# Feed-forward stage and second attention of a gated decoder in one block, with two query projections ahead of the last row tile's transposes

## The chip, the cores and the metric

The kernel runs on 1 core of a Trainium2 chip. The metric is the device time of one execution in microseconds; the time of a kernel is the median of its runs. In this text PE is the matrix engine (TensorE), ACT ScalarE, DVE VectorE, POOL GpSimd, SP the engine that issues the DMAs.

## The reference

A decoder of two layers works on 16 sequences of 64 rows and width 512, 1,024 rows in all. Layer 0 is a windowed cross attention and a feed-forward step with low-rank corrections; layer 1 is a cross attention of 32 query heads on 8 key heads, and a small mixture of low-rank experts. What matters here is the middle:

```python
# x: 16 x 64 x 512, after layer 0's attention
x = x + tanh(g_ffn[0]) * ffn(layernorm(x))            # x @ kernel + bias + (x @ A_b) @ B_b, one A, B for each pair of sequences
h = layernorm(x)
q = rope(h @ wq)                                      # 512 x 4096: 32 heads of 128
k = rope(ctx @ wk); v = ctx @ wv                      # 8 heads of 128, computed earlier
w = softmax(where(mask, q k^T / sqrt(128), -1e9))
x = x + tanh(g_xattn[1]) * ((w v) @ wo)
x = x + tanh(g_ffn[1]) * experts(layernorm(x))        # top 2 of 4
```

## The kernel before

The 1,024 rows are 8 tiles of 128 rows (`PAIRS`), each with two sequences; the width is 4 chunks of 128 (`KT`). The kernel is three blocks, one after the other. Each block gives every engine a list of instructions of its own; engines meet within a block by semaphores only, and at a block's end all of them meet before any goes on.

Block 1 is layer 0's attention. It also makes the keys and values of layer 1 and stores them in DRAM.

Block 2 (`layer_0_ffn`) goes over the tiles. For tile p, PE transposes the normalised rows (`transpose`, line 926), multiplies them in `base` (lines 934 and 943, plain float32) and adds the low-rank part in `lora` (line 958). DVE adds the result to x and normalises again (`update`, lines 889 to 895, writing `f_xn2`); PE transposes that (`again(p)`, line 953), ACT copies its rounded part to `xTh` (`high(p)`, line 861) and DVE the remainder to `xTl` (`low(p)`, line 900). The block's last steps on PE are, in order: `lora(7)`, three waits, the first query projection `att.q_tile(..., 0, ...)` of line 988, and `again(7)`. ACT ends with `high(7)`, DVE with `low(7)`. SP issues the loads of the next stage (`att.load_first`) and then waits at the end of the block.

A query projection (`q_tile`, by `three_passes`, line 87) makes one head of 128 for 512 rows, half of the rows: 12 matmuls (4 chunks, 3 products of high and low parts) of 128x512. Projections 0 to 3 read the columns of row tiles 0 to 3, projections 4 to 7 those of tiles 4 to 7. So projections 0 to 3 need nothing of tile 7.

Block 3 (`layer_1_attention`) treats 8 groups of 4 heads, 8 projections each (`QT`). Group 0's projections come first, the others beside the attention of the group before. Each projection i then passes through a loop of three engines: ACT copies the two halves of the bank crosswise to `qsw` (`swap`, line 1305, two copies), POOL multiplies `qsw` by the sines (`sine`, line 1407), DVE multiplies the bank by the cosines (`cosine`, line 1461) and adds the two (`rotate`, line 1473). Buffers and banks are two deep: `swap(i)` waits for `rotate(i-2)` (line 1303), projection i for `cosine(i-2)`. DVE's list is hand-ordered: cosine(0), cosine(1), rotate(0), cosine(2), rotate(1), and so on. Ahead of it DVE turns the mask into limits (lines 1453 and 1455). PE's list is projections 1 to 7, then `group(0)`: scores (line 1651), limited by DVE (line 1490) and so on.

Banks: the matrix engine writes to 8 banks. `ffn.eff_ps` (two) and `att.a_ps[0]` live through both blocks; projections use `a_ps[0]` and `eff_ps[1]` in turn, `again` uses `eff_ps[0]`. Block 2 has five more (`t1_ps`, `ax_ps`, `axT_ps`, `out_ps` of two), block 3 five others (`s_ps` of two, `o_ps` of two, `m_ps`).

Of the kernel before, what the change touches and what calls it, by code (L numbers as in the profile page):

```python
# [14 lines left out]

# [5 lines left out]
F32 = mybir.dt.float32  # L21
# [776 lines left out]
def layer_0_ffn(nc, a, x_all, ident, gates, xTh, xTl, ffn, att):  # L798
    with ExitStack() as ctx:  # L799
        al = Pool(nc, ctx, "f")  # L800
        kern, a_all, b_all, xn, norm1 = ffn.kern, ffn.a_all, ffn.b_all, ffn.xn, ffn.norm1
        xn2 = al.sb("xn2", [P, D])
        norm2 = RowNorm(al, "norm2")
        xnT = al.sb("xnT", [P, KT, P])
        ax = al.sb("ax", [P, 2 * RANK])
        axT = al.sb("axT", [INNER, P])

        t1_ps = al.ps("t1_ps", [P, KT, P])
        ax_ps = al.ps("ax_ps", [P, 2 * RANK])
        axT_ps = al.ps("axT_ps", [2 * RANK, P])  # L810
        out_ps = al.ps("out_ps", [P, 2, D])
        t2_ps = ffn.eff_ps[0][:].rearrange("p (k n) -> p k n", k=KT)
        s = {n: al.sem(n) for n in (
            "t1", "t1_ev", "ax", "ax_ev", "axT", "axT_ev", "base", "out",
            "x2", "t2", "hi", "lo", "ones")}
        block = ctx.enter_context(nc.Block())

        @block.sync
        def _(sp):
            att.load_first(sp, a)  # L820

        @block.gpsimd
        def _(pool):
            pool.memset(axT[2 * RANK:INNER, :], 1.0).then_inc(s["ones"], 1)
            pool.wait_ge(s["ones"], 1)
            norm2.start(pool)

            def tile(p, more=True):
                if more:
                    norm1.root(pool, p + 2)  # L830
                norm2.root(pool, p)

            for p in range(KT + 1):
                tile(p)
                if p:
                    att.wq_low(pool, 0, [p - 1])
            with pool.Fori(KT + 1, PAIRS - 2) as p:
                tile(p)
            tile(PAIRS - 2, False)
            tile(PAIRS - 1, False)  # L840

        @block.scalar
        def _(act):

            def transposed(p):
                act.wait_ge(s["t1"], p + 1)
                after(act, s["base"], p)
                act.activation(xnT[:], t1_ps[:], ACT.Copy).then_inc(s["t1_ev"], 1)

            def middle(p):  # L850

                act.wait_ge(s["ax"], p + 1)
                after(act, s["axT"], p)
                act.activation(ax[:], ax_ps[:], ACT.Copy).then_inc(s["ax_ev"], 1)
                act.wait_ge(s["axT"], p + 1)
                after(act, s["out"], p)
                act.activation(axT[0:2 * RANK, :], axT_ps[:], ACT.Copy).then_inc(s["axT_ev"], 1)

            def high(p):
                act.wait_ge(s["t2"], p + 1)  # L860
                act.activation(xTh[:, :, ds(p * P, P)], t2_ps, ACT.Copy).then_inc(s["hi"], 1)

            transposed(0)
            ffn.keep_b(act, 0)
            middle(0)
            transposed(1)
            ffn.keep_b(act, 1)
            middle(1)
            high(0)
            transposed(2)  # L870
            att.wq_high(act, 0)
            with act.Fori(2, PAIRS - 1) as p:
                middle(p)
                high(p - 1)
                transposed(p + 1)
            middle(PAIRS - 1)
            high(PAIRS - 2)
            high(PAIRS - 1)

        @block.vector  # L880
        def _(dve):
            def apply1(p):

                after(dve, s["t1"], p)
                norm1.apply(dve, xn[:], tile_of(x_all, p), p)

            def update(p):

                xp = tile_of(x_all, p)
                dve.wait_ge(s["out"], p + 1)  # L890
                dve.scalar_tensor_tensor(xp, tile_of(out_ps, p % 2), gates[:, 2:3], xp, ALU.mult, ALU.add).then_inc(s["x2"], 1)
                dve.wait_ge(s["x2"], p + 1)
                norm2.moments_of(dve, xp, p)
                after(dve, s["t2"], p)
                norm2.apply(dve, xn2[:], xp, p)

            def low(p):
                dve.wait_ge(s["hi"], p + 1)
                cols = ds(p * P, P)
                dve.tensor_tensor(xTl[:, :, cols], t2_ps, xTh[:, :, cols].bitcast(F32), ALU.subtract)\  # L900
                    .then_inc(s["lo"], 1)

            def tile(p, more=True, before=True):
                if more:
                    norm1.moments_of(dve, tile_of(x_all, p + 2), p + 2)
# [8 lines left out]
            with dve.Fori(1, PAIRS - 2) as p:  # L914
                tile(p)
# [902 lines left out]
```

## Time and profile before

| | us |
|---|---|
| median of 3 runs | 808.99 (807.88 to 809.95) |
| the profiled execution, whole | 809.58 |
| its span, first to last instruction | 807.8 |
| PE busy | 753.6 (93%) |
| DVE busy | 564.4 (70%) |
| ACT busy | 355.3 (44%) |
| POOL busy | 320.5 (40%) |
| block 1, block 2, block 3 in the span | 0 to 241, 241 to 302.6, 302.6 to 807.8 |

PE is busy nearly everywhere, so a stretch in which it is idle or at its lower clock stands out. The page's 40 slices are too coarse for the place that the change touches; the windows and the order of instructions between 290 and 340 us show it. Times in the rows are microseconds from the start of the span.

### The profile page before, as it was taken

How to read it: one execution, taken by the hardware profiler on the slowest of the kernel's cores; microseconds unless marked ns; L12 is line 12 of the kernel's file. 1: busy time of each engine (PE TensorE's matmuls, PEld its weight loads, DVE VectorE, ACT ScalarE, POOL GpSimd, SP SyncE). 2: the span in 40 equal slices, each digit the busy share in tenths (PEclk: the TensorE clock that was granted, in tenths of full speed). 3: DMA queues.
4: the chain of work that ended last, by engine and by line, in shares of the span. 5: the costliest groups of instructions: out<-in, count | busy, mean ns of one | idle time of the engine just before them, and what ended most of it. 6: DMA issues, size and time to landing. Idle time of an engine off the chain costs nothing.

```text
span 807.8 us, 16284 instructions
## 1 busy us (share of the span) xinstructions
PE 753.6 (93%) x6156; PEld 572.5 (71%) x6156; DVE 564.4 (70%) x916; ACT 355.3 (44%) x652; POOL 320.5 (40%) x251
## 2 busy tenths in 40 slices
PE   5899999999999989789999999899899999999896
PEld 3687777777875557667777777677677677677684
DVE  4898789878944755864964864955955946946866
ACT  5566665757544223344244343433343433433322
POOL 2745754476451313451432433424423423423012
PEclk9899999999999998999999999999999999999999
DMA  8432201220047010210310310310401301200002
GB/s 302 148 119 79 75 27 54 78 78 26 28 132 185 0 53 21 80 52 1 106 52 1 104 52 0 117 39 15 141 0 35 121 0 30 74 0 27 1 1 105
DMA packets 35410, 51.63 MB, mean 64 GB/s; under 512 B 5675, under 2 KB 17963, under 8 KB 35379
## 3 DMA queue, kind: packets, MB, share of 16 engines
q1 hardware_dynamic: 35235, 50.93, 19.7%
q8 instruction: 19, 0.31, 0.2%
q10 hardware_dynamic: 144, 0.29, 0.1%
q14 instruction: 12, 0.10, 0.0%
HBM read 40.73 MB, written 10.49 MB: 63 GB/s over the span
## 4 chain that ended last, share of the span: by engine, by line
PE 38%; DVE 14%; issue 5%; ACT 3%; POOL 1%; DVEq 0%; ACTq 0%; POOLq 0%
PE ffn_eff_ps L87 15%; PE att_a_ps L87 15%; PE g_o_ps L1661 4%; DVE ffn_kern L1490 3%; DVE g_smax L1498 2%; ACT ffn_b_all L1305 2%; DVE ffn_kern L1500 2%; PE g_s_ps L1681 2%; DVE ffn_lora L1473 2%; DVE all_x_all L1525 1%; DVE g_ssum L1504 1%; DVE ffn_kern L1508 1%; PE g_m_ps L1159 1%; DVE ffn_b_all L1461 1%; POOL g_wol L1413 1%
## 5 line engine op out<-in xcount | busy, mean ns | idle before, releaser
L1407 POOL TENSOR_TENSOR ffn_b_all<-ffn_b_all,att_sinq 128x512 f32<-128x512 f32 x64 | 82.3, 1291 | 212.1 <-ACT ffn_b_all L1305 212.1
L1330 ACT ACTIVATE g_oh<-g_o_ps 128x512 fp32r<-128x512 f32 x56 | 30.4, 595 | 102.7 <-PE g_o_ps L1661 102.6
L1473 DVE TENSOR_TENSOR ffn_lora<-ffn_b_all 128x512 f32<-128x512 f32 x64 | 58.1, 908 | 17.1 <-POOL ffn_b_all L1407 16.8
L1413 POOL TENSOR_TENSOR g_wol<-att_wo_land,g_woh 128x512 fp32r<-128x512 f32 x28 | 41.1, 1499 | 60.9 <-ACT g_woh L1311 60.9
L432 POOL TENSOR_TENSOR ffn_b_all<-ffn_b_all,a_srec 128x1504 f32<-128x1504 f32 x16 | 43.5, 2718 | 51.4 <-DVE a_srec L494 51.4
L87 PE MATMUL att_a_ps<-att_xTh,att_wql 128*128 128x512 f32 x128 | 52.1, 407 | 11.9 <-DVE ffn_b_all L1461 9.5
L1316 ACT ACTIVATE ffn_kern<-ffn_kern 128x512 f32<-128x512 f32 x32 | 20.2, 633 | 87.7 <-DVE ffn_kern L1500 87.7
L1305 ACT ACTIVATE ffn_b_all<-ffn_eff_ps 64x512 f32<-64x512 f32 x64 | 37.9, 592 | 43.1 <-PE ffn_eff_ps L87 36.1
L1305 ACT ACTIVATE ffn_b_all<-att_a_ps 64x512 f32<-64x512 f32 x64 | 37.9, 592 | 42.1 <-PE att_a_ps L87 31.4
L87 PE MATMUL ffn_eff_ps<-att_xTh,att_wql 128*128 128x512 f32 x128 | 53.8, 420 | 2.6 <-PEq L799 1.7
L1461 DVE TENSOR_TENSOR ffn_b_all<-ffn_eff_ps,att_cosq 128x512 f32<-128x512 f32 x32 | 22.1, 689 | 46.2 <-ACT ffn_b_all L1305 46.2
L1519 DVE TENSOR_TENSOR g_ol<-g_o_ps,g_oh 128x512 fp32r<-128x512 f32 x56 | 36.1, 687 | 24.5 <-ACT g_oh L1330 24.5
L87 PE MATMUL ffn_eff_ps<-att_xTh,att_wqh 128*128 128x512 f32 x128 | 51.0, 399 | 0.0
L87 PE MATMUL ffn_eff_ps<-att_xTl,att_wqh 128*128 128x512 f32 x128 | 51.0, 398 | 0.0
L87 PE MATMUL att_a_ps<-att_xTl,att_wqh 128*128 128x512 f32 x128 | 50.2, 392 | 0.0
L87 PE MATMUL att_a_ps<-att_xTh,att_wqh 128*128 128x512 f32 x128 | 50.1, 391 | 0.0
L1525 DVE SCALAR_TENSOR_TENSOR all_x_all<-att_a_ps,all_small,all_x_all 128x512 f32<-128x512 f32 x32 | 23.9, 747 | 31.6 <-PE att_a_ps L87 31.6
L87 PE MATMUL ffn_eff_ps<-g_woh,g_ol 128*128 128x512 f32 x112 | 44.3, 396 | 1.8 <-POOL g_wol L1413 1.8
L87 PE MATMUL att_a_ps<-g_woh,g_ol 128*128 128x512 f32 x112 | 45.0, 402 | 0.6 <-DVE ffn_b_all L1461 0.6
L1651 PE MATMUL g_s_ps<-att_kT,ffn_lora 128*64 128x64 f32 x1024 | 34.8, 229 | 10.6 <-DVE ffn_kern L1490 10.6
L87 PE MATMUL ffn_eff_ps<-g_woh,g_oh 128*128 128x512 f32 x112 | 44.3, 396 | 0.0
L87 PE MATMUL att_a_ps<-g_woh,g_oh 128*128 128x512 f32 x112 | 44.3, 395 | 0.0
(220 smaller groups left out, 2005.3 us busy)
## 6 DMA issues: line engine op xcount, KB each, us to landing
att_wq_land<-in_wq SPq DMA_DIRECT2D x8, 1024.0 KB, 6.0
att_wo_land<-in_wo SPq DMA_DIRECT2D x8, 1024.0 KB, 5.2
k_scratch<-ffn_kern SPq DMA_DIRECT2D x8, 512.0 KB, 2.6
v_scratch<-a_vrow SPq DMA_DIRECT2D x8, 512.0 KB, 3.3
att_kT<-k_scratch SPq DMA_DIRECT2D x8, 512.0 KB, 4.0
att_vr<-v_scratch SPq DMA_DIRECT2D x8, 512.0 KB, 3.4
a_ctx_t<-in_ctx SPq DMA_DIRECT2D x8, 256.0 KB, 3.1
a_land<-in_wk SPq DMA_DIRECT2D x8, 256.0 KB, 3.3
```

Of the source, the lines that this page charges most:

```text
L87: last = pe.matmul(out, w, m, start=(k == 0 and n == 0), stop=(k == k_steps - 1 and n == 2))
L432: pool.tensor_tensor(taps, taps, rows, ALU.mult).then_inc(s["norm"], 1)
L1305: act.activation(qsw[h:h + 64, i % 2], bank("q", i, first)[64 - h:128 - h, :], ACT.Copy)\
L1330: act.activation(oh[:, :, :, b], o_ps[b][:], ACT.Copy).then_inc(s["ohi"], 2)
L1407: pool.tensor_tensor(t, t, sinq[:].rearrange("p (o q) -> p o q", o=1).broadcast_to([P, D // SEQ, SEQ]), ALU.mult).then_inc(s["qsin"], 1)
L1413: pool.tensor_tensor(low[:, h], wo_land[:, h], high[:, h].bitcast(F32), ALU.subtract)\
L1461: dve.tensor_tensor(qcos[:, i % 2].rearrange(per_seq, q=SEQ), bank("q", i, first)[:].rearrange(per_seq, q=SEQ), cosq[:].rearrange("p (o q) ...
L1473: dve.tensor_tensor(qT[:, half * 8:half * 8 + 8, h, :], qcos[:, i % 2].rearrange(per_seq, q=SEQ), qsw[:, i % 2].rearrange(per_seq, q=SEQ), ...
L1519: dve.tensor_tensor(ol[:, :, :, b], o_ps[b][:], oh[:, :, :, b].bitcast(F32), ALU.subtract).then_inc(s["olo"], 2)
L1525: dve.scalar_tensor_tensor(x_all[:, t], bank("out", t)[:], gates[:, 1:2], x_all[:, t], ALU.mult, ALU.add).then_inc(s["x"], 1)
L1651: last = pe.matmul(s_ps[c % 2][side * SEQ:side * SEQ + SEQ, col:col + SEQ], qT[:, n, 2 * h + side, :], kT[:, n * SEQ:n * SEQ + SEQ], start ...
L1661: last = pe.matmul(o_ps[b][:, t % 2].rearrange("p h q -> p (h q)"), vr[r, t, :], PT[r, t, :], start=True, stop=True)
```

## The change

Blocks 2 and 3 become one block. `layer_0_ffn` no longer opens a block: it returns its five lists as functions, and block 3 calls them first on each engine (`feed.sync`, `feed.gpsimd` and so on). Its buffers stay allocated beside those of the attention, and its five banks are handed on: `out_ps` becomes `s_ps`, `t1_ps` and `ax_ps` become `o_ps`, `axT_ps` becomes `m_ps`. For that `ax_ps` and `axT_ps` are given a whole bank each.

The order at the seam changes on three engines. PE: projections 0 and 1, then `again(7)`, then projections 2 to 7, with a wait for tiles 4 to 7 ahead of projection 4. ACT: `high(7)` moves behind `swap(0)`. DVE: `low(7)` moves behind `cosine(0)`, the two instructions on the mask (now `limits`) behind `rotate(0)`. SP goes from `load_first` straight to the loads of the experts.

```diff
-def layer_0_ffn(nc, a, x_all, ident, gates, xTh, xTl, ffn, att):
-    with ExitStack() as ctx:
-        al = Pool(nc, ctx, "f")
...
-        t1_ps = al.ps("t1_ps", [P, KT, P])
-        ax_ps = al.ps("ax_ps", [P, 2 * RANK])
-        axT_ps = al.ps("axT_ps", [2 * RANK, P])
-        out_ps = al.ps("out_ps", [P, 2, D])
...
-        block = ctx.enter_context(nc.Block())
...
-            high(act, PAIRS - 1)
...
-            low(PAIRS - 1)
...
-            lora(PAIRS - 1)
-
-            pe.wait_ge(att.s["wq_lo"], KT)
-            pe.wait_ge(s["hi"], HALF)
-            pe.wait_ge(s["lo"], HALF)
-            att.q_tile(pe, att.a_ps[0][:], 0, xTh, xTl)
-            again(PAIRS - 1)
+def layer_0_ffn(al, a, x_all, ident, gates, xTh, xTl, ffn, att):
...
+    t1_bank, ax_bank, axT_bank = (al.ps(n, [P, D]) for n in ("t1_ps", "ax_ps", "axT_ps"))
+    t1_ps = t1_bank[:].rearrange("p (k n) -> p k n", k=KT)
+    ax_ps, axT_ps = ax_bank[:, 0:2 * RANK], axT_bank[0:2 * RANK, 0:P]
+    out_ps = al.ps("out_ps", [P, 2, D])
...
+    def ready(pe, tiles):
+        pe.wait_ge(s["hi"], tiles)
+        pe.wait_ge(s["lo"], tiles)
...
+    banks = [out_ps[:, 0], out_ps[:, 1], t1_bank[:], ax_bank[:], axT_bank[:]]
+    return FeedForward(sync, gpsimd, scalar, vector, tensor, ready, again, high, low, banks)
@@ layer_1_attention @@
-        s_ps = [al.ps("s_ps0", [P, D]), al.ps("s_ps1", [P, D])]
-        o_ps = [al.ps(f"o_ps{b}", [P, 2, GH, SEQ]) for b in range(2)]
+        feed = layer_0_ffn(Pool(nc, ctx, "f"), a, x_all, ident, gates, xTh, xTl, ffn, att)
+        s_ps = feed.banks[0:2]
+        o_ps = [bank.rearrange("p (t h q) -> p t h q", t=2, h=GH) for bank in feed.banks[2:4]]
...
+            feed.sync(sp)
             experts.load(sp, a)
...
+            feed.scalar(act)
             for i in range(QT):
                 swap(0, i, first=True)
+                if i == 0:
+                    feed.high(act, PAIRS - 1)
...
+            feed.gpsimd(pool)
             pool.wait_ge(s["tab_in"], 32)
...
-            dve.wait_ge(s["tab_in"], 32)
-            dve.wait_ge(s["mask_in"], 32)
...
...
+            feed.vector(dve)
+            dve.wait_ge(s["tab_in"], 32)
             for i in range(QT + 1):
                 if i < QT:
                     cosine(0, i, first=True)
+                if i == 0:
+                    feed.low(dve, PAIRS - 1)
                 if i:
                     rotate(0, i - 1)
+                if i == 1:
+                    limits()
...
-            for i in range(1, QT):
+            feed.tensor(pe)
+            feed.ready(pe, HALF)
+            for i in range(2):
+                project_q(0, i, first=True)
+            feed.again(pe, PAIRS - 1)
+            for i in range(2, QT):
+                if i == GH:
+                    feed.ready(pe, PAIRS)
                 project_q(0, i, first=True)
```

## Rows read from the trace of the kernel before

**Rows 1.** Page, busy time: engine, us busy (share of the span), instructions
```profile
PE 753.6 (93%) x6156; PEld 572.5 (71%) x6156; DVE 564.4 (70%) x916; ACT 355.3 (44%) x652; POOL 320.5 (40%) x251
```

**Rows 2.** Windows: stretch, length, busy us by engine, granted clock, DMA share, GB/s
```profile
245.00:290.00 45.00, 44.72 (x186) 24.14 (x185) 27.89 (x78) 14.12 (x34) 10.96 (x15) 1.00 0.34 91
...
296.10:299.50 3.40, 3.35 (x14) 2.26 (x12) 2.37 (x7) 0.37 (x1) 0.42 (x1) 1.00 0.00 0
299.50:302.60 3.10, 0.66 (x4) 0.42 (x4) 1.24 (x2) 0.60 (x1) 0.12 (x1) 0.91 0.00 0
302.60:306.00 3.40, 3.33 (x8) 2.69 (x9) 2.08 (x3) 1.19 (x2) 1.29 (x1) 0.50 0.46 121
...
311.00:320.00 9.00, 8.81 (x39) 6.76 (x38) 5.00 (x7) 3.55 (x6) 3.49 (x3) 1.00 0.00 1
...
330.00:340.00 10.00, 6.96 (x80) 6.30 (x81) 9.83 (x19) 2.14 (x4) 6.27 (x5) 0.83 0.24 67
```

**Rows 3.** Instructions of line 799, the end of block 2: duration ns min/median/max, start
```profile
L799 DVEq DRAIN  x1: 725/725/725, 301.7 to 301.7; - x1
```

**Rows 4.** Order of time, PE: start, us, instruction [idle before, releaser]
```profile
297.01 0.40 PE L87 MATMUL att_a_ps<-att_xTh,att_wqh 128*128 128x512 f32 x1
...
299.06 0.39 PE L87 MATMUL att_a_ps<-att_xTh,att_wqh 128*128 128x512 f32 x1
300.33 0.66 PE L953 MATMUL ffn_eff_ps<-all_small,f_xn 128*128 128x128 f32 x4 [0.89 <-DVE f_xn L142]
302.67 0.76 PE L87 MATMUL ffn_eff_ps<-att_xTh,att_wql 128*128 128x512 f32 x1 [1.68 <-PEq L799]
...
307.50 0.63 PE L87 MATMUL ffn_eff_ps<-att_xTh,att_wqh 128*128 128x512 f32 x1
```

**Rows 5.** Order of time, ACT, from tile 7's copy to the fourth swap
```profile
301.03 0.60 ACT L861 ACTIVATE att_xTh<-ffn_eff_ps 128x512 fp32r<-128x512 f32 x1 [4.55 <-PE ffn_eff_ps L953]
302.64 1.21 ACT L1305 ACTIVATE ffn_b_all<-att_a_ps 64x512 f32<-64x512 f32 x2 [1.02 <-PEq L799]
308.16 1.21 ACT L1305 ACTIVATE ffn_b_all<-ffn_eff_ps 64x512 f32<-64x512 f32 x2 [4.31 <-PE ffn_eff_ps L87]
311.37 1.21 ACT L1305 ACTIVATE ffn_b_all<-att_a_ps 64x512 f32<-64x512 f32 x2 [2.01 <-DVE ffn_lora L1473]
314.59 1.21 ACT L1305 ACTIVATE ffn_b_all<-ffn_eff_ps 64x512 f32<-64x512 f32 x2 [2.01 <-DVE ffn_lora L1473]
```

**Rows 6.** Order of time, DVE, same stretch
```profile
299.73 0.55 DVE L142 TENSOR_SCALAR f_xn<-all_x_all,f_norm_moments,f_norm_rstd 128x512 f32<-128x512 f32 x1 [0.73 <-POOL f_norm_rstd L138]
301.65 0.69 DVE L900 TENSOR_TENSOR att_xTl<-ffn_eff_ps,att_xTh 128x512 fp32r<-128x512 f32 x1 [1.38 <-ACT att_xTh L861]
302.74 0.69 DVE L1453 TENSOR_SCALAR att_cap<-att_cap 128x1024 f32<-128x1024 f32 x1 [0.39 <-PEq L799]
...
304.19 0.69 DVE L1461 TENSOR_TENSOR ffn_b_all<-att_a_ps,att_cosq 128x512 f32<-128x512 f32 x1
309.40 0.69 DVE L1461 TENSOR_TENSOR ffn_b_all<-ffn_eff_ps,att_cosq 128x512 f32<-128x512 f32 x1 [4.51 <-ACT ffn_b_all L1305]
310.01 1.27 DVE L1473 TENSOR_TENSOR ffn_lora<-ffn_b_all 128x512 f32<-128x512 f32 x1
```

**Rows 7.** Order of time, POOL, the sine of projection 1
```profile
309.45 1.29 POOL L1407 TENSOR_TENSOR ffn_b_all<-ffn_b_all,att_sinq 128x512 f32<-128x512 f32 x1 [4.15 <-ACT ffn_b_all L1305]
```

**Rows 8.** Order of time, SP: issue of the first of the experts' loads
```profile
302.61 0.38 SPq L1023 DMA_DIRECT2D exp_router_a<-in_router_A  x1
```

**Rows 9.** Order of time, PE: group 0's scores, chunks 0 and 1, then 2 and 3
```profile
325.98 2.09 PE L1651 MATMUL g_s_ps<-att_kT,ffn_lora 128*64 128x64 f32 x64
333.04 3.49 PE L1651 MATMUL g_s_ps<-att_kT,ffn_lora 128*64 128x64 f32 x64 [4.98 <-DVE ffn_kern L1490]
```

**Rows 10.** The kernel's end: a window (columns as in Rows 2), and a DVE instruction in it
```profile
798.00:800.00 2.00, 2.00 (x7) 0.46 (x4) 0.63 (x5) 1.26 (x2) 1.23 (x2) 0.50 0.00 0
799.79 1.41 DVE L1120 SCALAR_TENSOR_TENSOR all_x_all<-g_s_ps,exp_g,all_x_all 128x512 f32<-128x512 f32 x2 [1.37 <-PE g_s_ps L1107]
```

More of the change, by code:

```diff
@@ L14 @@
 from contextlib import ExitStack
+from collections import namedtuple
 import numpy as np
@@ L1158, in logits @@
             for k in range(KT):
-                last = pe.matmul(m_ps[:], self.xnT[:, t % 2, k], self.router_a[:, k], start=(k == 0), stop=(k == KT - 1))
+                last = pe.matmul(m_ps, self.xnT[:, t % 2, k], self.router_a[:, k], start=(k == 0), stop=(k == KT - 1))
             last.then_inc(self.m, 1)
@@ L1164, in keep @@
             dve.wait_ge(self.m, t + 1)
-            dve.tensor_copy(self.mid[:, t], m_ps[:]).then_inc(self.m_ev, 1)
+            dve.tensor_copy(self.mid[:, t], m_ps).then_inc(self.m_ev, 1)
 class AttentionInputs:
@@ L1251, in layer_1_attention @@
         xt_ps = ffn.eff_ps[0][:].rearrange("p (k n) -> p k n", k=KT)
-        m_ps = al.ps("m_ps", [P, MID + EXPERTS])
+        m_ps = feed.banks[4][:, 0:MID + EXPERTS]
         delta_ps, turn_ps = [a_ps[0], a_ps[1], s_ps[0], s_ps[1]], [bank[:, 0].rearrange("p h q -> p (h q)") for bank in o_ps]
@@ L1329, in two_high @@
                     for b in range(2):
-                        act.activation(oh[:, :, :, b], o_ps[b][:], ACT.Copy).then_inc(s["ohi"], 2)
+                        act.activation(oh[:, :, :, b], o_ps[b], ACT.Copy).then_inc(s["ohi"], 2)
                 def transposed(t):
@@ L1449, in _, with limits @@
         def _(dve):
-            dve.wait_ge(s["tab_in"], 32)
-            dve.wait_ge(s["mask_in"], 32)
-            flat = cap[:].rearrange("p t b k -> p (t b k)")
-            dve.tensor_scalar(flat, flat, 0.0, HUGE, ALU.not_equal, ALU.mult).then_inc(s["cap0"], 1)
-            dve.wait_ge(s["cap0"], 1)
-            dve.tensor_scalar(flat, flat, MASKED, None, ALU.add).then_inc(s["cap0"], 1)
-            dve.wait_ge(s["cap0"], 2)
+            def limits():
+                dve.wait_ge(s["mask_in"], 32)
+                flat = cap[:].rearrange("p t b k -> p (t b k)")
+                dve.tensor_scalar(flat, flat, 0.0, HUGE, ALU.not_equal, ALU.mult).then_inc(s["cap0"], 1)
+                dve.wait_ge(s["cap0"], 1)
+                dve.tensor_scalar(flat, flat, MASKED, None, ALU.add).then_inc(s["cap0"], 1)
+                dve.wait_ge(s["cap0"], 2)
             def cosine(g, i, first=False):
@@ L1518, in two_low @@
                         dve.wait_ge(s["ohi"], 2 * (PAIRS * g + u) + 2 * b + 2)
-                        dve.tensor_tensor(ol[:, :, :, b], o_ps[b][:], oh[:, :, :, b].bitcast(F32),
+                        dve.tensor_tensor(ol[:, :, :, b], o_ps[b], oh[:, :, :, b].bitcast(F32),
                                           ALU.subtract).then_inc(s["olo"], 2)
@@ L1752, in flamingo_gated @@
         att = AttentionInputs(al, k_dram, v_dram, ffn.eff_ps[1])
-        layer_0_ffn(nc, a, x_all, ident, gates, xTh, xTl, ffn, att)
         experts = Experts(Pool(nc, ctx, "exp"))
```

298 lines of the change are left out of this document (147 added, 151 removed).

## The prediction

> **What bounds the kernel now.** I read the page's busy times first: PE is busy 93% of the span [rows 1], so over most of it nothing is gained except by shortening PE's own work. Next I cut the seam between block 2 and block 3 into windows. Up to 299.5 us PE is full at a granted clock of 1.00. From 299.5 to 302.6 it works 0.66 us of 3.10, and the clock starts to fall; from 302.6 on it is busy but at 0.50, that is 1.2 instead of 2.4 GHz [rows 2]. So two kinds of loss stand side by side: idle time, and slow time behind it.
>
> The order of instructions says where the idle time is from. Projection 0's last matmul starts at 299.06; `again(7)` waits for the normalised rows of tile 7 until 300.33, though projections that need nothing of tile 7 are there to be done; then PE drains and waits until 302.67 [rows 4]. DVE comes last to the end of the block, its drain of 0.73 us starts at 301.7 [rows 3], since `low(7)` ends the chain again(7), high(7), low(7); the first instructions behind the seam follow on three engines at 302.64 to 302.74 [rows 4 to 6].
>
> Then I asked what ends last after the seam, since PE idle alone proves nothing. ACT's swaps show it. swap(1) waits 4.31 us for projection 1 and starts at 308.16. From there swaps are 3.22 us apart (311.37, 314.59), each waiting 2.0 us for a rotate [rows 5]. PE needs 12 x 0.228 = 2.73 us for a projection at full clock ((299.06 - 297.01) / 9 = 0.228 [rows 4]), so it is not PE that sets this pace but the loop swap 1.21, sine 1.29, end of rotate, next swap [rows 5 to 7]. That loop runs through to projection 7, and its end lets group 0's softmax begin. So the path is: projection 1 on PE, swap(1), then seven turns of a loop with a fixed pace. **What the seam costs is what it does to the start of that loop.** Time saved there goes to the end if what follows keeps its distances.
>
> **The change part by part.** I lay the new order out with the durations of the rows; the start is the last matmul of projection 0 at 299.06, which nothing in the change moves.
>
> PE. Projection 1 follows with no wait: starts 299.06 + 0.23 = 299.29, takes 2.73, PE is free at 302.02 and the last result is there at about 302.18. Before, it ended at 307.50 + 0.63 = 308.13 [rows 4]. The gain for this step is 5.95 us: 3.38 from the earlier start (299.29 for 302.67), 2.57 from the clock (before it took 308.13 - 302.67 = 5.46, now 2.73 and the tail of 0.16). That takes for granted that the clock stays at 1.00, as it was over projection 0, since PE now has no gap [rows 2]. `again(7)` starts at about 302.05; its rows were ready at 299.73 + 0.55 = 300.28 [rows 6], so its wait costs nothing now. It ends 0.6 to 0.66 later, at 302.7. Projection 2 follows.
>
> ACT. swap(0) needs projection 0 (299.45) and runs 299.5 to 300.7, under projection 1. Then `high(7)` is queued ahead of swap(1). It waits for `again(7)`, 302.7, and the next ACT instruction can go some 0.5 to 0.6 later (its duration is 0.60 [rows 5]): swap(1) starts at 303.2 rather than at 302.2. So of the 5.95 us, **1.0 us goes back to again(7) and high(7) in front of swap(1)**: swap(1) gains 308.16 - 303.2 = 4.96.
>
> DVE. cosine(0) at 300.7 is covered. `low(7)` runs 303.3 to 304.0, before swap(1) ends at 304.4, so it is covered by 0.4 us; without that cover it would cost up to its 0.69. cosine(1) at 304.4, rotate(0) ends 1.27 + 0.61 later, 306.3, as in rows 6 (309.40 to 311.28). Then `limits`, which before lay ahead of cosine(0), where DVE had nothing to do until 309.40 anyway. Now it stands in the loop: 304.19 - 302.74 = 1.45 us for the two [rows 6], 306.3 to 307.75. In that time swap(2) runs (1.21 us from 306.4), to 307.6. So cosine(2) comes about 0.15 us late. Rotate(1) must wait for sine(2) anyway, which starts with the end of swap(2) and takes 1.29 [rows 7]; it ends at 309.0, after cosine(2) (308.4). So I take 0 for limits; its bounds are 0 and, if DVE's list held the whole of it on the path, 1.45.
>
> PE again. Projection 3 waits for cosine(1) (305.1) and is done at about 308.2, before swap(3) wants it at 309.6. Projection 4's added wait for tile 7 (`low(7)`, 304.0) is long over. The loop is at its pace from swap(2) on: 306.4 for 311.37, gain 4.97; swap(3) 309.6 for 314.59, gain 5.0.
>
> SP. The experts' loads, issued at 302.61 [rows 8], come right behind `load_wq(1)`, without SP's wait at the end of block 2. Their data are wanted in the last stage, those of `load_wq(1)` only after swap(7), and the window after the seam, where their DMA share was 0.46, has nothing that waits for it [rows 2]: 0 to either side. POOL's list only loses the seam.
>
> The banks. Whole banks for `ax_ps` and `axT_ps`: whether they shared one before, no row shows. PE is busy 44.72 of 45.00 us in block 2 [rows 2], so no more than 0.3 us can be won there, and ACT's small copies from these banks would have to grow past PE's work beside them to lose any. I take 0, with 0.3 us to either side.
>
> The last price is the distance kept behind the loop. Group 0's first softmax steps, scores and projections are all released by semaphores of this chain; the data they load (keys, mask, weights) are there long before. So nothing that stands at a fixed time can swallow the gain. **The sum**: 5.95 - 1.0 = 4.95, less about 0.05 for the added semaphores and rounding: 4.9 us. Bounds: down to 3.5 if `limits` is exposed in full, up to 5.9 if `high(7)` in fact did not hold swap(1). Against the profiled execution: 809.58 - 4.9 = 804.7 (span 807.8 to 802.9). That execution was 0.6 us above the median of 808.99; the change is a difference, so on the median it gives **804.1**.
>
> What the shift does to the clock elsewhere is open. The clock was low also behind the loop: group 0's chunks 2 and 3 of scores take 3.49 us where chunks 0 and 1 took 2.09 [rows 9], in a window at 0.83 on average, that is some (1 - 0.83) x 10 / 0.5 = 3.4 us at the low level; but DVE is busy 9.83 of its 10 us there and sets the pace [rows 2]. At the end of the kernel, PE at 0.50 holds DVE up by 1.37 us [rows 10]. These stretches come after idle time of PE, and they need not fall alike after a shift of 5 us. The Trainium skill, "TensorE: Matmul & The Clock Gate", section "Part 1: The HAM clock gate", says that the gate's monitor runs free and is not set back by the kernel, so where a change of clock falls depends on the phase. No run so far shows that here; by that rule the low stretches could miss or outlast these two places (802.7 to 805.2, the third rival), by the rows alone they move with the chain and the sum stays as it is.
>
> **The rivals.**
>
> 1. *Limits and the moved copies are on the loop.* For it: DVE and ACT take their lists in order, and three steps have been put into the first turns. Against it: the covers worked out above. It would cost 1.45, and low(7)'s 0.69 at worst: 4.9 - 2.1 = 2.8 us gained, 806.2. Chance 0.10.
>
> 2. *The gain does not get through*: something late in group 0 or after waits for what hasn't moved. For it: PE is 93% busy, and a stage bound by other engines can swallow a gain. Against it: DVE's 9.83 of 10 us [rows 2] follow directly on the last rotate, and its releasers move with it. It would give 807.0 to 809.0. Chance 0.08.
>
> 3. *The clock's stretches fall elsewhere.* At the end of the kernel a clock that stays high gives back up to the 1.37 us that DVE waits [rows 10]: 802.7. In group 0 a low stretch as long as the one over projection 1 (302.67 to 308.13, 5.5 us [rows 4]) instead of 3.4 puts 2.1 us more of PE's time at half speed, which costs 1.05 if DVE's work hides none of it: 805.2. Chance 0.15; for it speaks that PE waits 4.98 us ahead of the one place [rows 9], so that the fall hangs on idle time, against it that DVE's pace covers much of PE's there.
>
> 4. *Slower: the loop runs at the low clock.* PE works 2.73 of each 3.22 us in the loop. Were the clock to fall there, a projection would take 12 x 0.44 = 5.3 us ((307.50 - 302.67) / 11 = 0.44 [rows 4]) and PE would set the pace: 2.1 us lost for each of projections 2 to 7. From three such projections on (6.3 us lost) the gain of 4.9 is gone; with all six the time is 804.1 + 12.6 = 816.7, with four 812.5. Against it: with the same work and gaps the window 311 to 320 is at 1.00, and projections 0 and 1 now come back to back before it [rows 2]. Chance 0.06.
>
> 5. *The change doesn't do what it says*: banks or buffers handed on need waits that hold PE between the stages. The lists show none in the first projections. It would give 808 to 810. Chance 0.03.
>
> **How the numbers follow.** The forecast as worked out, 803.3 to 805.2 (the gain 3.8 to 5.7), has 0.58. A measurement of this kernel can tell about 0.3% from no change, 2.4 us: faster is below 806.6. Faster: 0.58 + 0.10 + 0.15 + 0.01 of rival 2 = 0.84, of which I hold back 0.04, since rival 1's 806.2 is close to the border: 0.80. Within 0.3%: 0.07 of rival 2, 0.02 of rival 5, and the 0.04: 0.13. Slower by more than 0.3%: rival 4's 0.06 and 0.01 of rival 5: 0.07. The range for 8 in 10 takes in the forecast, rival 3 to both sides and most of rival 1: 802.5 to 806.9.
>
> **What would show it right or wrong.** In the changed kernel's trace: PE without a gap from projection 0 through `again(7)`, at a granted clock of 1.00 in all windows from 290 to 310; projection 1 done at about 302.2; swap(1) at 303.2 right behind high(7), and released by it or by `again(7)`, not by projection 1; swap(2) at 306.4 released by a rotate; `limits` at 306.3 with cosine(2) at most 0.2 us after swap(2) ends; swap(7) at 306.4 + 5 x 3.22 = 322.5. Group 0's chunks 2 and 3 of scores 5 us earlier. Wrong would be: a low clock after 302, a pace above 3.3 us in the loop, or the last part of the kernel nearer to its old times than the loop's end.

## The result

| | us | ratio to before (95% interval) |
|---|---|---|
| before, beside it | 809.57 median (807.71 to 811.82) | |
| changed kernel | 804.66 median (802.26 to 806.73) | 0.995 (0.9932 to 0.9968) |
| changed kernel, second series | 805.08 | 0.9965 (0.9949 to 0.998) |
| changed kernel, third series | 804.77 | 0.9957 (0.9938 to 0.9975) |

The change made the kernel 0.35 to 0.5% faster; 804.1 was predicted. The ratios are not quotients of the two medians. By the ratios the gain is 2.8 to 4.0 us, by the medians beside each other 4.91, 2.30 and 3.62 us; 4.9 was predicted, and the second series' interval, which ends at 0.9949 (4.1 us), does not reach it. The profiled execution took 804.7 us, its span 802.9, as the sum had it. The traces show how far that agreement is earned.

Granted clock at the seam, columns as in [rows 2], changed kernel:

```profile
298.00:300.00 2.00, 2.00 (x10) 1.67 (x9) 0.72 (x4) 1.19 (x2) 0.55 (x1) 1.00 0.00 0
300.00:302.00 2.00, 2.00 (x12) 1.67 (x12) 0.67 (x1) 0.17 (x1) 1.29 (x1) 1.00 0.00 0
302.00:304.00 2.00, 2.00 (x11) 1.62 (x10) 1.00 (x2) 1.61 (x3) 0.26 (x1) 1.00 0.00 0
304.00:306.00 2.00, 2.00 (x10) 1.42 (x9) 2.00 (x3) 0.33 (x1) 1.03 (x1) 1.00 0.00 0
```

PE is full and at 2.4 GHz, where before it had 0.66 us of work in 3.10 and then half the clock [rows 2]. Changed kernel in order of time, PE first (first and last matmul of projection 1, again(7), first of projections 2 and 4), then ACT:

```profile
298.47 0.39 PE L89 MATMUL ffn_eff_ps<-att_xTh,att_wql 128*128 128x512 f32 x1
...
300.96 0.39 PE L89 MATMUL ffn_eff_ps<-att_xTh,att_wqh 128*128 128x512 f32 x1
301.19 0.60 PE L829 MATMUL ffn_eff_ps<-all_small,f_xn 128*128 128x128 f32 x4
301.55 0.48 PE L89 MATMUL att_a_ps<-att_xTh,att_wql 128*128 128x512 f32 x1
...
307.82 0.47 PE L89 MATMUL att_a_ps<-att_xTh,att_wql 128*128 128x512 f32 x1 [0.37 <-DVE ffn_b_all L1463]
```

```profile
298.67 1.21 ACT L1303 ACTIVATE ffn_b_all<-att_a_ps 64x512 f32<-64x512 f32 x2 [3.00 <-PE att_a_ps L89]
301.83 0.60 ACT L834 ACTIVATE att_xTh<-ffn_eff_ps 128x512 fp32r<-128x512 f32 x1 [1.94 <-PE ffn_eff_ps L829]
302.45 1.21 ACT L1303 ACTIVATE ffn_b_all<-ffn_eff_ps 64x512 f32<-64x512 f32 x2
305.67 1.21 ACT L1303 ACTIVATE ffn_b_all<-att_a_ps 64x512 f32<-64x512 f32 x2 [2.01 <-DVE ffn_lora L1475]
308.88 1.21 ACT L1303 ACTIVATE ffn_b_all<-ffn_eff_ps 64x512 f32<-64x512 f32 x2 [2.00 <-DVE ffn_lora L1475]
```

Line 1303 is the swap, 834 high(7). Against [rows 5]: swap(1) no longer waits 4.31 us for PE but stands right behind high(7), and the pace of the loop is 3.22 us as before. DVE, the limits in their new place behind rotate(0):

```profile
304.30 1.28 DVE L1475 TENSOR_TENSOR ffn_lora<-ffn_b_all 128x512 f32<-128x512 f32 x1
305.50 0.68 DVE L1455 TENSOR_SCALAR att_cap<-att_cap 128x1024 f32<-128x1024 f32 x1
306.22 0.69 DVE L1457 TENSOR_SCALAR att_cap<-att_cap 128x1024 f32<-128x1024 f32 x1
306.99 0.69 DVE L1463 TENSOR_TENSOR ffn_b_all<-att_a_ps,att_cosq 128x512 f32<-128x512 f32 x1
```

The trace of the changed kernel is 0.81 us ahead already at projection 0 (295.33 for 296.14), where the change has done nothing yet. So I measure from projection 0's first matmul, written +, and cut the rest of the execution at places that all kernels share: last swap of group 0's projections, issue of the last load of keys, start of DVE's last row (the last two updates of x). Every number is a difference of two rows.

| trace | start of projection 0 | to the 4th swap | to swap(7) | swap(7) to last load of keys | to the last update | to the end of the span |
|---|---|---|---|---|---|---|
| before | 296.14 | 18.45 | 31.32 | 357.80 | 117.74 | 4.80 |
| changed | 295.33 | 13.55 | 26.41 | 357.67 | 116.87 | 6.62 |
| difference | -0.81 | -4.90 | -4.91 | -0.13 | -0.87 | +1.82 |

**Between these two traces the seam gave 4.91 us, and it went through the 358 us behind it untouched.** The other four differences sum to +0.01 and explain nothing of the change; that they cancel is luck. What they come from is taken up below, and so is what of the 4.91 the medians show.

### The profile page after: what moved, and what is told of

The parts are those of the page before. It is cut to its first block, busy times and chain, and to the rows that moved or that the text cites. A ratio compares the mean times of both kernels' runs of the same rounds, so it can differ in the third digit from the quotient of the medians.

```text
span 802.9 us, 16274 instructions
## 1 busy us (share of the span) xinstructions
PE 749.8 (93%) x6156; PEld 569.9 (71%) x6156; DVE 564.5 (70%) x916; ACT 355.8 (44%) x652; POOL 320.6 (40%) x251
## 4 chain that ended last, share of the span: by engine, by line
PE 45%; DVE 14%; issue 5%; ACT 3%; POOL 1%; DVEq 0%; ACTq 0%; POOLq 0%
PE ffn_eff_ps L89 16%; PE att_a_ps L89 15%; PE f_t_ps L1669 4%; PE f_out_ps L950 3%; DVE ffn_kern L1492 3%; DVE g_smax L1500 2%; DVE ffn_kern L1502 2%; ACT ffn_b_all L1303 2%; PE f_out_ps L1689 2%; DVE ffn_lora L1475 2%; DVE all_x_all L1527 1%; DVE g_ssum L1506 1%; PE f_ax_ps L941 1%; PE f_out_ps L957 1%; PE f_axT_ps L1155 1%
## 5 line engine op out<-in xcount | busy, mean ns | idle before, releaser
L1328 ACT ACTIVATE g_oh<-f_t_ps 128x512 fp32r<-128x512 f32 x28 | 16.7, 598 | 102.7 <-PE f_ax_ps L1669 102.5
L1659 PE MATMUL f_out_ps<-att_kT,ffn_lora 128*64 128x64 f32 x1024 | 35.0, 229 | 10.6 <-DVE ffn_kern L1492 10.6
L89 PE MATMUL ffn_eff_ps<-g_wol,g_oh 128*128 128x512 f32 x112 | 44.2, 395 | 0.0
```

The lines of the kernel that those rows point to most:

```text
L89: last = pe.matmul(out, w, m, start=(k == 0 and n == 0), stop=(k == k_steps - 1 and n == 2))
L1659: last = pe.matmul(s_ps[c % 2][side * SEQ:side * SEQ + SEQ, col:col + SEQ], qT[:, n, 2 * h + side, :], kT[:, n * SEQ:n * SEQ + SEQ], start ...
```

## The experiments

**Is it the same in another execution?** The changed kernel, twice more.

> The changed kernel once more, on this chip, as the measure for the other three. From projection 0's first matmul to the fourth swap the trace of the changed kernel has 308.88 - 295.33 = 13.55 us, that of before 314.59 - 296.14 = 18.45: I expect 13.5 to 13.6 again. The whole gain was 4.9 us, but in the two traces it is made of 4.9 at the seam, 0.8 that the changed kernel was ahead at the seam already, 0.9 that its last stage was shorter (clock 1.00 in it, not 0.50) and 1.8 that its last stores took longer. If the last three are chance, they come out otherwise here and the 4.9 at the seam stays; if they belong to the change, they come again.

> The changed kernel once more, beside the others on this chip. From projection 0 to the fourth swap +13.55. Ahead of projection 0 and after the last update of x it may differ by the 1 to 2 us that it differed by in its first two traces (span after the last update's start 6.62 and 4.99).

Measured: 13.57 and 13.58 us to the fourth swap (295.24 to 308.81 in the first), 26.43 and 26.40 to swap(7). Projection 0 started at 295.24 and 296.08, and 4.99 and 5.68 us lay behind the last update. Over all 13 traces of this case the start is between 295.08 and 296.45 and the last stretch between 4.77 and 6.62 us, with both extremes of the latter in kernels that have the same last instructions. Both vary between executions of the changed kernel too (295.24 to 296.08, and 4.99 to 6.62), so I put neither down to the change. The start goes with where the clock was low in the first 36 us: with one low stretch, at 14 to 21 us, it is 295.08 to 295.12 (four traces); with low stretches there and at about 29 to 35 us, 295.24 to 295.65 (three); with one only after 28 us, 295.84 to 296.45 (six). Version with high(7) behind and limits spread (start 295.11), then the changed kernel's third trace (296.08):

```profile
14.00:21.00 7.00, 5.14 (x20) 2.92 (x15) 6.97 (x6) 5.83 (x9) 1.00 (x1) 0.53 0.66 252
29.00:36.00 7.00, 5.26 (x27) 3.94 (x28) 6.90 (x7) 3.68 (x6) 4.15 (x3) 1.00 0.69 228
```

```profile
14.00:21.00 7.00, 7.00 (x46) 4.72 (x43) 6.97 (x6) 5.02 (x8) 0.35 (x1) 1.00 0.64 243
29.00:36.00 7.00, 5.59 (x13) 4.34 (x14) 6.93 (x7) 1.81 (x3) 3.60 (x2) 0.52 0.62 203
```

The stretch to the last update was 116.88 and 116.31 (116.87 in the first trace of the changed kernel); that one is taken up below.

**The block alone.** The changed kernel with the order of before at the seam:

```diff
-            for i in range(2):
-                project_q(0, i, first=True)
+            project_q(0, 0, first=True)
             feed.again(pe, PAIRS - 1)
-            for i in range(2, QT):
+            for i in range(1, QT):
...
             feed.scalar(act)
+            feed.high(act, PAIRS - 1)
             for i in range(QT):
...
             feed.vector(dve)
+            feed.low(dve, PAIRS - 1)
             dve.wait_ge(s["tab_in"], 32)
+            limits()
             for i in range(QT + 1):
```

> One block and shared banks, but at the seam the order of before: PE projection 0, again(7), projection 1; ACT high(7) ahead of swap(0); DVE low(7), then the limits, then cosine(0). PE keeps its gap of 0.9 us ahead of again(7) and loses only the wait at the end of the block. If the clock stays up with that gap: projection 1 done 7.5 us after projection 0's start, swap(1) at +7.5, swap(2) at +10.7, fourth swap at +13.9 (before 18.45, changed 13.55): 4.5 of the 4.9 us come from the block alone. If the gap of 0.9 is enough for the clock to fall, projection 1 takes 5.3 and the fourth swap comes at +16.5: 1.9 of the 4.9 us.

Measured: 806.36 us, ratio 0.9974 (0.9957 to 0.9992); fourth swap at +14.60, so 3.85 of the 4.9 us. PE, again(7) and the first matmul of projection 2:

```profile
300.04 0.66 PE L829 MATMUL ffn_eff_ps<-all_small,f_xn 128*128 128x128 f32 x4 [0.90 <-DVE f_xn L144]
304.17 0.50 PE L89 MATMUL att_a_ps<-att_xTh,att_wql 128*128 128x512 f32 x1 [0.69 <-DVE ffn_b_all L1462]
```

The clock held over the gap of 0.90 us: projection 1 ran from 300.45 and swap(1) began at 303.51, +7.67. The miss of 0.7 us against the expected 13.9 is in the second row: projection 2 writes the bank that cosine(0) reads, and cosine(0) stood behind low(7) and the limits. I had followed the wait of the swaps and forgotten that of the bank. The ratio gives 2.1 us (0.65 to 3.5) for the whole execution.

**The order alone.** The kernel before, with projection 1 ahead of again(7) in block 2:

```diff
             att.q_tile(pe, att.a_ps[0][:], 0, xTh, xTl)
+            att.q_tile(pe, att.a_ps[1][:], 1, xTh, xTl)
             again(PAIRS - 1)
...
-            for i in range(1, QT):
+            for i in range(2, QT):
                 project_q(0, i, first=True)
```

> Two blocks as before, but PE does projection 1 ahead of again(7), in block 2. Only the order of PE changes. Projection 1 should run at full clock, done 6.1 us after projection 0's start. The seam then still stands: again(7), high(7), low(7), drain, all go on at +8.9. Swap(0) at +8.9, swap(1) at +10.1 (before +12.0), third swap +13.3, fourth +16.5 if the clock holds: 2.0 of the 4.9 us. PE is idle for some 2.3 us at the seam, now behind projection 1: if the clock falls there, projections 2 and 3 take 5.3 us each, and the fourth swap comes at +18 to +20, no gain or a loss.

Measured: 809.9 us, ratio 1.002 (1.0006 to 1.0035), 0.2% slower; fourth swap at +19.17, 0.7 later than before. PE, first matmuls of projections 2 and 3, and the windows:

```profile
305.52 0.80 PE L87 MATMUL att_a_ps<-att_xTh,att_wql 128*128 128x512 f32 x1 [3.95 <-DVE ffn_b_all L1462]
...
310.81 0.58 PE L87 MATMUL ffn_eff_ps<-att_xTh,att_wql 128*128 128x512 f32 x1
```

```profile
302.00:304.00 2.00, 0.00 (x0) 0.00 (x0) 1.37 (x2) 0.95 (x3) 0.00 (x0) 1.00 0.00 0
304.00:306.00 2.00, 0.48 (x1) 0.48 (x2) 1.70 (x4) 1.61 (x3) 1.42 (x2) 0.60 0.74 166
306.00:308.00 2.00, 2.00 (x6) 1.54 (x6) 1.66 (x2) 0.00 (x0) 1.10 (x1) 0.50 0.14 39
```

The idle time wasn't removed but gathered into one stretch of 3.95 us behind projection 1. The clock fell, projection 2 took 5.29 us (310.81 - 305.52) and swap(2) waited for it. So the two parts don't add: order alone -0.7, block alone 3.85, both 4.9. The order pays only once the seam has gone. (Projection 2 waits for cosine(0), which here stands behind the end of the block and the limits.)

**Is it idle time that lets the clock fall, and what is that share worth?** The kernel before, with matmuls of no use in PE's two gaps:

```diff
             att.q_tile(pe, att.a_ps[0][:], 0, xTh, xTl)
+            for _ in range(4):
+                pe.matmul(att.a_ps[1][:], att.wqh[:, 0, 0:DK], xTh[:, 0, 0:D], start=True, stop=True)
             again(PAIRS - 1)
+            for _ in range(5):
+                pe.matmul(att.a_ps[1][:], att.wqh[:, 0, 0:DK], xTh[:, 0, 0:D], start=True, stop=True)
```

> The kernel before, two blocks and its order, with matmuls of no use in PE's two gaps at the seam: four of 128x512 ahead of again(7) and five behind it, into the bank that projection 1 overwrites later. They move the end of block 2 by 0.3 us at most. If the idle time is what lets the clock fall, PE now keeps 2.4 GHz, projection 1 takes 2.75 us for 5.46, and swap(1) and all behind it come 2.3 to 2.7 us sooner after projection 0's start (fourth swap at +15.8 to +16.2 for +18.45), though nothing else is changed. If the clock falls for another reason, projection 1 takes 5.4 again and the fourth swap comes at +18.5 to +18.8.

Measured: 807.48 us, ratio 0.9992 (0.998 to 1.0005); fourth swap at 312.41 - 296.43 = +15.98, expected 15.8 to 16.2. Windows, and projection 1's first matmul:

```profile
301.00:303.00 2.00, 1.47 (x9) 0.95 (x7) 0.69 (x1) 0.66 (x2) 0.00 (x0) 1.00 0.00 0
303.00:306.00 3.00, 3.00 (x14) 2.48 (x15) 2.08 (x3) 1.16 (x3) 1.31 (x1) 1.00 0.54 136
```

```profile
302.96 0.47 PE L87 MATMUL ffn_eff_ps<-att_xTh,att_wql 128*128 128x512 f32 x1 [0.53 <-PEq L799]
```

Projection 1 starts at +6.53 as before, but at full clock. Nothing but useless work was added, and the loop's swaps come 2.47 us sooner: that is the clock's share between these traces (2.57 in the prediction), and idle time is its cause. The other traces agree: in the eleven in which PE waits 0.9 us at most between projection 0 and projection 2 (the changed kernel three times, block alone, gaps filled and all that follow) the clock stays at 1.00 from 296 to 320 us, in the two with more idle time (before, order alone) it falls. But the whole execution did not gain 2.47 us: that would be a ratio of 0.9969, below the interval of 0.998 to 1.0005, which allows 1.6 us at most.

**The limits.** The changed kernel with the limits ahead of cosine(0):

```diff
             dve.wait_ge(s["tab_in"], 32)
+            limits()
             for i in range(QT + 1):
...
-                if i == 1:
-                    limits()
```

> The changed kernel with the limits ahead of cosine(0), where DVE has 0.5 us idle, instead of behind rotate(0). My sum had their 1.45 us in the loop at no cost, since rotate(1) waits for the sine of projection 2 anyway. If so the fourth swap stays at +13.55 within 0.1 us. If they were on the path, it comes up to 1.4 us sooner.

Measured: 805.0 us, 0.9958 (0.9943 to 0.9973); fourth swap at +13.61. So the limits cost nothing in the loop. But the other place isn't free either. Its trace, DVE, then POOL:

```profile
299.17 0.69 DVE L1455 TENSOR_SCALAR att_cap<-att_cap 128x1024 f32<-128x1024 f32 x1
299.89 1.76 DVE L1457 TENSOR_SCALAR att_cap<-att_cap 128x1024 f32<-128x1024 f32 x1
301.69 0.69 DVE L1463 TENSOR_TENSOR ffn_b_all<-att_a_ps,att_cosq 128x512 f32<-128x512 f32 x1
```

```profile
299.81 1.29 POOL L1408 TENSOR_TENSOR ffn_b_all<-ffn_b_all,att_sinq 128x512 f32<-128x512 f32 x1 [1.21 <-ACT ffn_b_all L1303]
```

The second limit takes 1.76 us for the 0.69 that it takes in the changed kernel: it starts 0.08 us after the sine of projection 0 and ends 0.55 us after it. Cosine(0) is then 1.9 us later than in the changed kernel (+6.57 for +4.65) and projection 2 starts at +7.3 for +6.2; here high(7) covers that, since swap(2) would have come only at +10.3.

**The 1.0 us of high(7) in front of swap(1).** The changed kernel with high(7) behind swap(1), low(7) behind rotate(0), and the limits ahead of cosine(0):

```diff
                 swap(0, i, first=True)
-                if i == 0:
+                if i == 1:
                     feed.high(act, PAIRS - 1)
...
+            limits()
             for i in range(QT + 1):
...
-                if i == 0:
-                    feed.low(dve, PAIRS - 1)
...
                 if i == 1:
-                    limits()
+                    feed.low(dve, PAIRS - 1)
```

> The changed kernel with high(7) behind swap(1) instead of ahead of it, low(7) behind rotate(0), the limits ahead of cosine(0). My sum had 1.0 us going back to again(7) and high(7) in front of swap(1). If so, swap(1) comes right behind projection 1 (+6.1 for +7.1), and every later swap about 1.0 us sooner: fourth swap at +12.5, time 1.0 us under the changed kernel. If the loop is held by something else, nothing changes (+13.55).

Measured: 804.6 us, 0.9958 (0.9942 to 0.9975); swap(1) at +6.06, but the fourth swap at +13.63: no gain. PE:

```profile
303.39 0.50 PE L89 MATMUL att_a_ps<-att_xTh,att_wql 128*128 128x512 f32 x1 [0.85 <-DVE ffn_b_all L1463]
```

Projection 2 waited for cosine(0) behind the stretched limit; I had moved two things at once. The same with the limits' two instructions one each behind rotate(1) and rotate(2):

```diff
...
                 if i == 1:
-                    limits()
+                    feed.low(dve, PAIRS - 1)
+                if i in (2, 3):
+                    limits(i - 2)
```

> The changed kernel with high(7) behind swap(1) and low(7) behind rotate(0), and the two instructions on the mask one each behind rotate(1) and rotate(2), where DVE waits 1.3 us in each turn. With the limits ahead of cosine(0) the same move of high(7) had given nothing (fourth swap at +13.63): the second limit took 1.75 us beside a sine, cosine(0) came late, and projection 2, which waits for its bank, started at +7.3 instead of +6.2. If that is the whole reason, projection 2 starts at +6.2 again, and the fourth swap comes at +12.5 to +12.6, swap(7) at +25.4, 1.0 us under the changed kernel. If 1.0 us can't be won there at all, +13.55.

Measured: 803.36 us, 0.9947 (0.9929 to 0.9965); fourth swap at 307.60 - 295.11 = +12.49, swap(7) at +25.34. The 1.06 us are there between the traces, as the sum had them; by the medians it is 1.4 us less than the changed kernel's third series (804.77), which ran beside it.

**Does the loop set the pace?** Four buffers each for the products of cosine and swap in the first eight projections:

```diff
+        def sw_of(i, first):
+            return ffn.b_all[:, (6, 7, 0, 1)[i % 4] if first else 6 + i % 2]
+
+        def cos_of(i, first):
+            return ffn.b_all[:, (4, 5, 2, 3)[i % 4] if first else 4 + i % 2]
...
-                if not first or i >= 2:
+                if not first:
                     act.wait_ge(s["qrot"], n - 1)
+                elif i >= 4:
+                    act.wait_ge(s["qrot"], n - 3)
...
```

It was run on the changed kernel, on the version with high(7) behind and the limits first, and on the one with high(7) behind and the limits spread.

> The changed kernel with four buffers in the first eight projections, high(7) left ahead of swap(1). If the loop's two buffers set the pace, swap(7) comes at +24.0 after projection 0's start instead of +26.4, and the time is 2.4 us lower. If not, +26.4.

> As the kernel with high(7) behind swap(1), and in the first eight projections the products of cosine and swap go through four buffers each instead of two (free parts of the same array), so that a swap waits for the rotate four before. My theory says that the loop, not PE, sets the pace of 3.22 us; with four buffers PE should set it, at about 2.9 us (2.73 and the start behind a wait). Swap(7) then comes at +23.7 us after projection 0's start (before 31.3, changed 26.4), 2.7 us under the changed kernel, and since what follows keeps its distances the time is 2.7 us lower too. If the pace is that of the bank (a projection waits for the cosine two before) or of DVE, it stays near 3.2 and the gain is 1.0 or less.

> The same with four buffers for the first eight projections. With four buffers the pace was 2.72 us, PE's own, but projections 2 or 4 had started late behind the limits (swap(7) at +24.0 and +24.6). Without that, swap(2) comes at +9.4 and swap(7) at about +23.1: 3.3 us under the changed kernel, 8.2 under the kernel before, of which all should reach the end.

| | median us | ratio to before | swap(7) |
|---|---|---|---|
| on the changed kernel | 803.78 | 0.9936 (0.9915 to 0.9956) | +24.59 |
| high(7) behind, limits first | 802.93 | 0.9937 (0.9915 to 0.9959) | +23.98 |
| high(7) behind, limits spread | 800.98 | 0.9916 (0.9898 to 0.9935) | +22.85 |

The last one, ACT:

```profile
308.42 1.21 ACT L1312 ACTIVATE ffn_b_all<-ffn_eff_ps 64x512 f32<-64x512 f32 x2 [1.51 <-PE ffn_eff_ps L89]
311.14 1.21 ACT L1312 ACTIVATE ffn_b_all<-att_a_ps 64x512 f32<-64x512 f32 x2 [1.51 <-PE att_a_ps L89]
```

The pace is 2.72 us and each swap waits for PE, not for a rotate: the buffers were the bound, and with four of them PE is. In the first two versions a limit still held one bank back (swap(7) at 24.6 and 24.0 instead of the expected 24.0 and 23.7); in the first of them the swaps come sooner, so that the second limit meets a sine inside the loop too and takes 1.68 us. The last version is **the best of the case, 800.98 us beside 808.39 of before**, 3.56 us ahead of the changed kernel at swap(7) (26.41 - 22.85), and 3.8 by the medians of the same series (804.77 - 800.98). I had expected swap(7) 8.2 us sooner than before and all of it to reach the end: it came 8.47 sooner, but the medians differ by 7.4 us, and the ratio gives 6.8.

**The clock behind the seam.** No kernel was made for this; the traces above tell it. From swap(7) to the last load of keys all take 357.67 to 357.85 us, but two: 358.45 (the block alone) and 358.46 (limits first). In both the clock falls once more, some 31 us after swap(7), in group 0's output projections. Windows of the limits-first kernel, then of the changed kernel, whose swap(7) is only 0.15 us later:

```profile
352.00:354.00 2.00, 2.00 (x8) 1.51 (x7) 1.38 (x1) 0.00 (x0) 1.75 (x2) 0.61 0.59 155
354.00:356.00 2.00, 2.00 (x7) 1.57 (x6) 0.99 (x3) 0.00 (x0) 0.00 (x0) 0.54 0.95 368
```

```profile
352.00:354.00 2.00, 2.00 (x10) 1.61 (x9) 1.23 (x1) 0.00 (x0) 1.91 (x2) 1.00 0.42 115
354.00:356.00 2.00, 1.41 (x7) 0.83 (x6) 1.72 (x3) 0.00 (x0) 0.00 (x0) 1.00 1.01 393
```

The work and the waits before it are the same to 0.02 us in DVE's and ACT's lists up to there; only the clock differs, and it costs 0.6 to 0.8 us. At the end of the kernel it is the same, at two places. One is a low stretch that begins 48 to 51 us ahead of the last update, the other a late one that begins 6 to 7 us ahead of it. The distance from the last load of keys to the last update falls into four groups by them:

| low stretch | us | traces |
|---|---|---|
| neither | 116.27 to 116.31 | changed kernel (third trace), block alone, best version |
| the early one only | 116.85 to 116.88 | changed kernel (first two traces), limits first |
| the late one only | 117.74 to 117.99 | before, order alone, gaps filled, high(7) behind with limits first and with limits spread, four buffers on the changed kernel |
| both | 118.42 | four buffers, high(7) behind, limits first |

The early one, changed kernel, first trace and third:

```profile
748.00:751.00 3.00, 3.00 (x9) 2.36 (x8) 2.90 (x8) 1.73 (x5) 0.00 (x0) 0.50 0.00 0
```

```profile
748.00:751.00 3.00, 3.00 (x16) 2.22 (x15) 2.90 (x7) 1.73 (x5) 0.00 (x0) 1.00 0.00 0
```

The late one, version with high(7) behind and limits spread, then the changed kernel without it:

```profile
789.00:792.00 3.00, 2.68 (x7) 1.28 (x8) 2.07 (x12) 0.95 (x4) 0.00 (x0) 0.55 0.00 0
```

```profile
790.00:792.00 2.00, 1.48 (x6) 0.83 (x8) 1.76 (x10) 0.55 (x3) 0.48 (x2) 1.00 0.00 0
```

Alone, the early one costs 0.54 to 0.61 us, the late one 1.4 to 1.7, for the same instructions. The early one comes and goes between executions of one kernel. Whether the late one does is open: none of the changed kernel's three traces had it, but a single trace of each other kernel can't tell.

**What of the gain the whole executions show.** In all twelve comparisons with before the ratio (of 808 us) gives a smaller gain than the distance to swap(7) does against the one trace of before, by 0.9 to 2.3 us: 2.8 to 4.0 for 4.9 in the changed kernel, 0.65 for 2.48 with the gaps filled, 6.8 for 8.47 in the best version. Among the changed versions the two agree (3.8 for 3.56 above). That points at the trace of before: its execution took 809.58 us, where the medians of before are 809.57 in the first series and 807.38 to 808.39 in the later ones. One reading is that in other executions of before the clock falls at the seam for less time or not at all, since the gaps-filled kernel, which takes just that away, gains so little. No run shows it: there is no second trace of before.

## Why the prediction was right

Its steps, measured from projection 0's start (before: 296.14):

| step | predicted | measured |
|---|---|---|
| projection 1 done | +6.04 | +6.02 |
| swap(1), behind high(7) | +7.06 | +7.12 |
| swap(2) | +10.26 | +10.34 |
| fourth swap | +13.46 | +13.55 |
| swap(7) | +26.4 | +26.41 |
| group 0's score chunks 2 and 3 | 4.9 sooner | 31.99 for 36.90, 4.91 sooner |

- *Idle start and clock, 5.95 us.* Right between the traces: projection 1 is done 5.97 us sooner (+6.02 for +11.99). The clock's part, 2.57, is shown by itself as 2.47. Its cause, idle time, was argued from windows and is now shown from both sides: filling the gaps kept the clock, gathering them lost it again.
- *1.0 us back to again(7) and high(7).* Right: 1.06 came out when high(7) stood behind swap(1). It took two experiments, since the first was masked by the limits.
- *Limits at 0.* Right in its number. The reason (rotate(1) waits for the sine) holds, but I missed what stands beside it: the limits in this loop run while POOL is idle, while ahead of cosine(0) one of them runs against a sine and takes 1.76 us. Rival 1 fell.
- *What follows keeps its distances.* Right to 0.13 us over 358. Rival 2 as it was put, 807.0 to 809.0, fell. That all of the gain reaches the end is not shown for the medians, as said above: they differ by 2.3 to 4.9 us. The sum treats the one trace of before as any execution of it, and that step is unproven.
- *Rival 4*, the loop at the low clock, fell for the changed kernel: the windows are at 1.00. The order alone shows its price, 5.29 us for a projection.
- *Rival 3*, the clock's stretches elsewhere. I gave it 0.15 and put it at either side of the forecast. It happened: the changed kernel's last stage was 0.87 us shorter, without the late stretch and with the early one. The bound of 1.37 was somewhat small: the late stretch is worth 1.4 to 1.7, and the early one, which I had not seen, 0.54 to 0.61 more. In group 0 the low stretch over the scores grew from 3.4 us [rows 2] to 6.8 in the changed kernel. By the windows, with the share below 1.00 times the length, twice, since the clock is at half: (0.82 + 1 + 1 + 0.58) x 2.

```profile
324.00:326.00 2.00, 0.00 (x0) 0.00 (x0) 2.00 (x2) 1.16 (x3) 2.00 (x3) 0.59 0.00 0
326.00:328.00 2.00, 0.68 (x13) 0.71 (x15) 2.00 (x6) 0.00 (x0) 2.00 (x2) 0.50 0.00 0
328.00:330.00 2.00, 2.00 (x43) 2.00 (x42) 1.97 (x4) 0.54 (x1) 2.00 (x2) 0.50 0.00 0
330.00:332.00 2.00, 2.00 (x24) 1.75 (x21) 1.97 (x6) 0.65 (x2) 0.56 (x1) 0.71 0.19 27
```

  It cost nothing, as DVE covered it (1.97 of each 2 us). Nor is its growth the change's: chunks 2 and 3 of the scores take 3.68 us in the changed kernel, but also in order alone and gaps filled, which have the blocks of before, and 3.31 with high(7) behind and limits first. The place that costs, behind it in the output projections, I had not seen. The page of the Trainium skill that I cited, "TensorE: Matmul & The Clock Gate", section "Part 1: The HAM clock gate", says that where the clock changes depends on the phase; these traces agree with that so far as three executions of the changed kernel differ in it (the early stretch, twice in three) and so do kernels with the same work at the same distances.

The figure for the total, 804.1 against 804.66, 805.08 and 804.77, is 0.6 to 1.0 too low, which is less than the medians' own differences in before (807.38 to 809.57). Of its exactness in the profiled span (802.9) only the 4.9 is the prediction's; the rest is luck, as the four other differences cancelled. The sum's own bounds were 3.5 and 5.9 us of gain, and the forecast took 3.8 and 5.7 without a reason; nothing hung on it.

## What to carry to other kernels

At a seam, look for the loop that starts behind it and price the seam by what it does to that loop's first turn; a change of PE's order alone may only move the idle time to where the clock falls on more work. When two engines stand in a loop with a third, ask of each step that you put in not only whose list it delays but which bank or buffer it frees late, and whether it runs beside an engine that slows it. And compare traces piece by piece from a common instruction: here four differences of up to 1.8 us that have nothing to do with the seam cancelled to 0.01. Take more than one trace of the kernel before, too: all distances here hang on a single one, and the whole executions give 0.9 to 2.3 us less than it does.

## What the runs showed of the hardware that I had not expected

- A DVE instruction on one SBUF operand (128x1024, 0.69 us beside an idle POOL) takes 1.76 us when it starts 0.08 us after a POOL multiply of 1.29 us, and ends 0.55 us behind it. The rotate does the same: 1.28 us beside a sine, ending 0.55 us behind it, but 0.68 where it starts before the sine (four buffers on the changed kernel). The one that starts second is held up, and that can be POOL. In the block alone the limit starts 0.02 us ahead of the sine, and the sine takes 1.80 us; the cosines, which read a bank and one SBUF operand, take 0.69 us beside sines. DVE, then POOL:

```profile
302.69 0.69 DVE L1456 TENSOR_SCALAR att_cap<-att_cap 128x1024 f32<-128x1024 f32 x1
```

```profile
302.71 1.80 POOL L1407 TENSOR_TENSOR ffn_b_all<-ffn_b_all,att_sinq 128x512 f32<-128x512 f32 x1 [3.38 <-ACT ffn_b_all L1303]
```

- A gap of 0.90 us left PE's clock at 1.00; idle stretches of 0.9 and 1.7 us with 0.66 us of work between them [rows 4] lowered it, and so did one of 3.95 us. Ahead of group 0's score chunks 2 and 3 PE waits 3.61 us in the three kernels with four buffers; the clock fell there in two of them (the chunks took 3.44 and 3.47 us), not in the third, the best version (2.08 us). Its row and windows:

```profile
324.89 2.08 PE L1671 MATMUL f_out_ps<-att_kT,ffn_lora 128*64 128x64 f32 x64 [3.61 <-DVE ffn_kern L1504]
```

```profile
320.00:325.00 5.00, 1.39 (x47) 1.28 (x45) 4.46 (x7) 2.70 (x5) 4.42 (x3) 1.00 0.01 3
325.00:330.00 5.00, 3.80 (x72) 3.34 (x72) 4.93 (x11) 1.26 (x2) 3.12 (x3) 1.00 0.13 31
```

- The last stores, always of the same 2 MB, took 4.77 to 6.62 us from the last update's start to the end of the span, between traces of one kernel too (6.62, 4.99, 5.68).
